# One-bank accumulator units, and three of eight key tiles of the full layers' values as float32r pairs split on GpSimd, with a new order of the work

**Profiler page.** How to read it: one execution, slowest core, us unless ns; L and a number is a source line. 1 busy time by engine, 2 the same in 40 slices (tenths; PEclk the granted TensorE clock), 3 DMA queues, 4 the chain that set the end, 5 groups by cost and what they waited for, 6 DMA issues and landing times.

```text
span 1369.7 us, 21765 instructions
## 1 busy us (share of the span) xinstructions
PE 1280.9 (94%) x8800; PEld 1008.7 (74%) x8800; DVE 807.0 (59%) x1758; ACT 578.6 (42%) x911; POOL 213.7 (16%) x262
## 2 busy tenths in 40 slices
PE   6879889999999999999999999999999999999897
PEld 5758777667688766667788767778787777767686
DVE  3534456596637765765767477666567776655342
ACT  4324353254444534344543435435445343363341
POOL 0000000232212013002320121111120221222000
PEclk9989999999999999999999999999999999999999
DMA  5000020100002010000020111000020100000000
GB/s 191 1 1 0 1 58 21 24 20 7 1 1 47 2 24 13 12 1 1 1 47 2 40 47 24 2 1 1 1 47 2 24 19 22 17 2 16 16 1 31
DMA packets 20610, 27.04 MB, mean 20 GB/s; under 512 B 3488, under 2 KB 14240, under 8 KB 20512
## 3 DMA queue, kind: packets, MB, share of 16 engines
q1 hardware_dynamic: 20512, 25.66, 6.7%
HBM read 8.61 MB, written 4.19 MB: 9 GB/s over the span
## 4 chain that ended last, share of the span: by engine, by line
PE 85%; DVE 7%; ACT 4%; issue 2%; POOL 1%; DMA 1%; SPq 1%; ACTq 0%; DVEq 0%
PE ring L799 28%; PE ring L852 24%; PE ring L1103 9%; PE ring L1084 5%; PE ring L1067 5%; PE ring L843 5%; PE ring L1001 1%; PE ring L880 1%; DVE part_max L1682 1%; PE ring L1036 1%; PE ring L1071 1%; ACT probs L1165 1%; ACT cprobs L1315 1%; PE ring L830 1%; ACT probsT L1173 1%
## 5 line engine op out<-in xcount | busy, mean ns | idle before, releaser
L852 PE MATMUL ring<-probsT,vt 128*128 128x256 f32 x1536 | 357.7, 384 | 17.8 <-ACT probsT L1173 15.6
L852 PEld LDWEIGHTS ring<-probsT,vt 128*128 128x128 f32 x1536 | 288.2, 192 | 64.6 <-ACT probsT L1173 18.3
L1315 ACT ACTIVATE cprobs<-ring 128x1024 f32<-128x1024 f32 (+1 forms) x160 | 149.8, 939 | 230.6 <-PE ring L1084 229.8
L1165 ACT ACTIVATE probs<-ring,neg_max 128x1024 f32<-128x1024 f32 x96 | 107.0, 1115 | 175.9 <-DVE neg_max L1394 122.4
L1682 DVE TENSOR_REDUCE part_max<-ring 128x2 f32<-128x1024 f32 (+2 forms) x112 | 126.9, 1145 | 64.0 <-PE ring L1067 42.7
L1067 PE MATMUL ring<-ks,qs 96*128 96x512 f32 (+3 forms) x384 | 107.4, 378 | 8.4 <-ACT cprobs L1315 2.9
L1173 ACT COPY probsT<-ring 128x512 f32<-128x512 f32 x192 | 101.5, 592 | 22.5 <-PE ring L843 22.5
L1084 PE MATMUL ring<-qs,ks 98*128 98x512 f32 x288 | 106.4, 441 | 4.0 <-DVE part_max L1682 1.6
L1393 DVE TENSOR_REDUCE shift_max<-ring 128x1 f32<-128x1024 f32 x64 | 78.2, 1223 | 54.1 <-PE ring L799 49.2
L799 PE MATMUL ring<-h_hi,q_hi 128*128 128x512 f32 x256 | 106.7, 417 | 1.9 <-ACT cprobs L1315 0.8
L843 PE MATMUL ring<-consts,probs 128*128 128x128 f32 x768 | 102.0, 277 | 0.8 <-ACT probs L1165 0.8
(11 more groups left out here) (226 smaller groups left out, 2170.0 us busy)
## 6 DMA issues: line engine op xcount, KB each, us to landing
qs<-q_hi SPq DMA_DIRECT2D x32, 128.0 KB, 2.3
qs<-q_hi SPq DMA_DIRECT2D x64, 64.0 KB, 2.0
x<-x_dram SPq DMA_DIRECT2D x3, 1024.0 KB, 6.3
qs<-q_lo SPq DMA_DIRECT2D x16, 128.0 KB, 2.3
qs<-max_rows SPq DMA_DIRECT2D x128, 2.0 KB
qs<-q_lo SPq DMA_DIRECT2D x32, 64.0 KB, 2.0
out_dram<-z SPq DMA_DIRECT2D x4, 512.0 KB, 2.8
out_dram<-x SPq DMA_DIRECT2D x4, 512.0 KB, 2.8
```

What stands on the lines that cost most here:

```text
L852: last = mm(o[:, ct * QUARTER:(ct + 1) * QUARTER], vt[:, j, ct * P:(ct + 1) * P], probsT[:, qi % (NQ - 1), j, :], start=j == 0, stop=j == ...
L1165: A(probs[:, ti % 2, :], flat(full_name(l, b, ("s", ti))), ACT.Exp, bias=neg_max[:, ti:ti + 1], accum_out=row_sum[:, ti:ti + 1]).then_inc( ...
L1315: A(causal_probs(step, n), heads(name)[:, :, 0:n], ACT.Exp).then_inc(read_done[chain[name], "act"], 1)
```

**Old kernel.**

| | before |
|---|---|
| time, median of 3 runs | 1380.72 us (1375.98 to 1381.16) |
| the profiled execution | 1371.4 us, span 1369.7 us |
| TensorE (PE) busy | 1280.9 us, 94% of the span |
| VectorE (DVE) busy | 807.0 us, 59% |
| ScalarE (ACT) busy | 578.6 us, 42% |
| GpSimd (POOL) busy | 213.7 us, 16% |

**Reference program.**

```python
# L0 and, after a group norm, with an output projection, L1 and L3 (n = 1024, c = 256)
attn = jax.nn.softmax(jnp.einsum('bnm,bmj->bnj', Q, K), axis=-1)
out = jnp.einsum('bcj,bij->bci', V, attn).reshape(b, c, h, w)
return gamma[0] * out + x
...
# L2, causal, 8 heads of 32
sim = jnp.einsum('bhid,bjd->bhij', q, k)
sim = jnp.where(causal, neg, sim)
attn = jax.nn.softmax(sim, axis=-1)
out = jnp.einsum('bhij,bjd->bhid', attn, v)
av = _ln(out + xs, ln2_g, ln2_b)
ff = _ln(_ln(av, ff_ln1_g, ff_ln1_b) @ ff_w1 + ff_b1, ff_ln2_g, ff_ln2_b)
y = jax.nn.gelu(ff, approximate=False) @ ff_w2 + ff_b2 + av
```

**Patch.** Two-bank units are made one-bank ones, except the scores of the full layers, the queries and keys of L0 and the wide row maxima: the token transposes (`xt` becomes `xta` and `xtb`), the normed transposes (`xn`), the queries (`q`, `q2`), the exponents of the causal part (two parts of two heads) and the values. `probsT` has two quarters in place of three. For the key tiles 0 to 2 (`PAIRED`) GpSimd makes float32r pairs of the values (once in each pass of a layer) and of the turned probabilities (for each of the eight query tiles), the low parts written over the float32 data; `full_values` does the key tiles 3 to 7 in float32 and then the three split ones as pairs. The order strings of all engines are new. The reciprocal of the causal sums is transposed in the place of its result.

```diff
@@ -39,41 +39,45 @@
 
 ORDER = {
     "PE": (
-        "0Fc4gF02F4Fh02Fe670Fe235F740FFF1F375F407FFF1F03456FFF707FFF01F350F2F4602F456F012F456FFF0F723F567FFF0cF76540F"
...
+        "0Fc4F670F2F45g0F723F5g70F23e6FFF0F723F5g07FFF1F03456FFF707FFF076F54731F5F0743125F703F125F704FFF1F035F740FFF1"
...
@@ -94,6 +98,9 @@
 LN_SLOTS = 4
+
+
+PAIRED = 3
 def ahead(n):
...
@@ -120,9 +127,10 @@
         if l == "L0":
-            out = [("q", 0), ("k", 0), ("v", 0), ("s", 0), ("s", 1), ("v", 1), ("s", 2)]
+            out = [("q", 0), ("k", 0), ("v", 0), ("v", 1), ("s", 0), ("s", 1), ("v", 2), ("v", 3), ("s", 2)]
         else:
-            out = [("gn", 0), ("q", 0), ("v", 0), ("v", 1), ("s", 0), ("s", 1), ("q", 1), ("v", 2), ("v", 3), ("s", 2)]
+            out = [("gn", 0), ("q", 0)] + [("v", i) for i in range(TPH)] + [("s", 0), ("s", 1), ("q", 1)]
+            out += [("v", i) for i in range(TPH, NT)] + [("s", 2)]
         out += turn(0) + [("s", 3)] + turn(1) + [("s", 4)] + turn(2) + [("o", 0), ("s", 5)] + turn(3)
...
@@ -166,9 +174,9 @@
     if k == 0:
-        ahead = [("xn", 1)] + max_events(2) + [("shift", 2)]
+        ahead = [("xna", 1), ("xnb", 1)] + max_events(2) + [("shift", 2)]
     elif k == 1:
-        ahead = [("q2", 1)] + max_events(3) + [("shift", 3), ("kv", 1)]
+        ahead = [("q2a", 1), ("q2b", 1)] + max_events(3) + [("shift", 3), ("kv", 1)]
     elif k == 2:
...
@@ -179,7 +187,12 @@
 def opening():
-    return [("xn", 0), ("q2", 0), ("kv", 0), ("vt", 0)] + max_events(0) + max_events(1) + [("shift", 0), ("shift", 1)]
+    return [("xna", 0), ("xnb", 0), ("q2a", 0), ("q2b", 0), ("kv", 0), ("vt", 0)] + max_events(0) + max_events(1) + [("shift", 0), ("shift", 1)]
+
+
+def tokens(hf):
+
+    return [("xta", hf), ("xtb", hf)]
 def causal_schedule():
...
@@ -191,7 +204,7 @@
         for jt in range(TPQ * (qi + 1)):
-            base.append(("exp", k, jt, step))
+            base += [("exp", k, jt, step, part) for part in exponent_parts(k, jt)]
             if len(pending) == LAG:
...
@@ -248,7 +261,10 @@
     for n, e in full_events(scores_early):
-        out.append((full_name(*FULL[n], e), "act" if e[0] in ("s", "t", "v") else "dve", 1 if e[0] in ("gn", "o", "t") else 2))
+        l, b = FULL[n]
+        for u in (("qa", e[1]), ("qb", e[1])) if l != "L0" and e[0] == "q" else (e,):
+            wide = e[0] == "s" or l == "L0" and e[0] in "qk"
+            out.append((full_name(l, b, u), "act" if e[0] in ("s", "t", "v") else "dve", 2 if wide else 1))
     return out
...
@@ -256,9 +272,7 @@
         return 1 if e[-1] == 2 and e[5] - e[4] <= P else 2
-    if e[0] == "exp":
-        return 1 if queries(e[1], e[2]) <= P else 2
-    return 2 if e[0] in ("xt", "xn", "q2") else 1
+    return 1
 def causal_units():
...
@@ -289,6 +303,11 @@
             if e[0] not in NO_UNIT]
+
+
+def exponent_parts(k, jt):
+
+    return (2,) if queries(k, jt) <= P else (0, 1)
 def queries(k, jt):
...
@@ -416,7 +435,7 @@
         KIB = 1024
-        r_x, r_y, r_z, r_h, r_g, r_v, r_p, r_t = (region(k) for k in (8, 8, 8, 16, 16, 8, 8, 24))
+        r_x, r_y, r_z, r_h, r_g, r_v, r_p, r_t = (region(k) for k in (8, 8, 8, 16, 16, 11, 8, 22))
         r_xs, r_an, r_c, r_s, r_f, r_q2, r_ks = (region(k) for k in (8, 8, 12, 16, 8, 16, 4))
...
@@ -426,10 +445,13 @@
         ks0 = shared("ks0", [P, N], r_g + 4 * KIB, F32R)
-        vt = shared("vt", [P, NT, C], r_v)
+
+        vt, vt_lo = (shared(n, [P, NT, C], r_v, d) for n, d in (("vt", F32), ("vt_lo", F32R)))
+        vt_hi = shared("vt_hi", [P, PAIRED, C], r_v + 8 * KIB, F32R)
         probs = shared("probs", [P, 2, N], r_p)
         h_full = shared("h_full", [P, CT, N], r_h + 8 * KIB)
-        probsT = shared("probsT", [P, NQ - 1, NT, QUARTER], r_t)
+        probsT, probsT_lo = (shared(n, [P, 2, NT, QUARTER], r_t, d) for n, d in (("probsT", F32), ("probsT_lo", F32R)))
+        probsT_hi = shared("probsT_hi", [P, 2, PAIRED, QUARTER], r_t + 16 * KIB, F32R)
         def gn_stats(l, b):
...
@@ -542,6 +562,7 @@
         diag_masked = sem("diag_masked")
+        pair_step, vt_split, probs_split = sem("pair_step"), sem("vt_split"), sem("probs_split")
         split_step = sem("split_step")
...
@@ -619,6 +640,12 @@
             return slot(name).rearrange("p b (s n) -> p (b s) n", n=HALF * width[name] // 4)
+        def part_heads(part):
+            return slice(0, 4) if part == 2 else slice(2 * part, 2 * part + 2)
+
+        def exponent_tiles(name, n):
+            return slot(name)[:, 0, :].rearrange("p (s n) -> p s n", n=n)
+
         def two_tiles(name):
...
@@ -701,14 +728,32 @@
             pool.wait_ge(setup, 2)
+            def pair(hi, lo, src, step):
+                pool.tensor_copy(hi, src).then_inc(pair_step, 1)
+                pool.wait_ge(pair_step, step)
+                return pool.tensor_tensor(lo, src, hi.bitcast(F32), ALU.subtract)
+
+            def pieces(l):
+                return ([("gn", 0)] if l != "L0" else []) + [("v", 0)] + [("t", ti) for ti in range(NT)]
+
             def full_chain():
-                n = 0
-                for l, b in FULL:
-                    if l == "L0":
-                        continue
-                    n += 1
-                    pool.wait_ge(gn_var_ready, n)
-                    pool.tensor_tensor(gn_rstd[:, :], gn_var[:, :], half_neg[:, 0:CT], ALU.pow).then_inc(gn_rstd_ready, 1)
+                start = {("gn", 0): ("t", 5)}
+                for n, (kind, ti) in full_order(pieces, {"L0": {}, "L1": start, "L3": start}):
+                    l, b = FULL[n]
+                    if kind == "gn":
+                        pool.wait_ge(gn_var_ready, normed(n))
+                        pool.tensor_tensor(gn_rstd[:, :], gn_var[:, :], half_neg[:, 0:CT],
+                                           ALU.pow).then_inc(gn_rstd_ready, 1)
+                    elif kind == "v":
+                        wait_read(pool, full_name(l, b, ("v", (PAIRED - 1) // 2 if l == "L0" else PAIRED - 1)))
+                        paired = slice(0, PAIRED)
+                        pair(vt_hi[:, :, :], vt_lo[:, paired, :], vt[:, paired, :],
+                             n * (NT + 1) + 1).then_inc(vt_split, 1)
+                    else:
+                        wait_read(pool, full_name(l, b, ("t", 2 * ti)))
+                        at = (slice(None), ti // 2 % 2, slice(0, PAIRED), slice((ti % 2) * P, (ti % 2 + 1) * P))
+                        pair(probsT_hi[at], probsT_lo[at], probsT[at],
+                             n * (NT + 1) + ti + 2).then_inc(probs_split, 1)
                     yield
...
@@ -844,24 +889,28 @@
                 last.then_inc(filled["f"], 1)
-            def full_values(l, b, qi):
+            def full_values(l, b, n, qi):
                 wait_read(pe, full_name(l, b, ("t", 4 * qi + 3)))
                 o = open_unit(full_name(l, b, ("o", qi)))[:, 0, :]
                 for ct in range(CT):
-                    for j in range(NT):
-                        last = mm(o[:, ct * QUARTER:(ct + 1) * QUARTER], vt[:, j, ct * P:(ct + 1) * P],
-                                  probsT[:, qi % (NQ - 1), j, :], start=j == 0, stop=j == NT - 1)
-                        if ct == CT - 1 and j == NT - 1:
-                            last.then_inc(filled["f"], 1)
-                        if j % TPH == TPH - 1:
-                            yield
+                    own, cs = o[:, ct * QUARTER:(ct + 1) * QUARTER], slice(ct * P, (ct + 1) * P)
+                    for j in range(PAIRED, NT):
+                        mm(own, vt[:, j, cs], probsT[:, qi % 2, j, :], start=j == PAIRED, stop=False)
+                    yield
+                    if ct == 0:
+                        pe.wait_ge(vt_split, n + 1)
+                        pe.wait_ge(probs_split, n * NT + 2 * qi + 2)
+                    last = product(own, [([w[:, j, cs] for w in (vt_hi, vt_lo)],
+                                          [p[:, qi % 2, j, :] for p in (probsT_hi, probsT_lo)]) for j in range(PAIRED)],
+                                   first=False)
+                    if ct == CT - 1:
+                        last.then_inc(filled["f"], 1)
+                    yield
             def keyed_values(l, b, i):
                 o = open_unit(full_name(l, b, ("v", i)))
-                for n in range(2):
-                    ts = slice((2 * i + n) * P, (2 * i + n + 1) * P)
-                    last = product(o[:, n, 0:C + 2], [([s[:, c, ts] for s in h], [u[:, c, :] for u in wvo[l]])
-                                                      for c in range(CT)])
+                last = product(o[:, 0, 0:C + 2], [([t[:, c, i * P:(i + 1) * P] for t in h], [u[:, c, :] for u in wvo[l]])
+                                                  for c in range(CT)])
                 last.then_inc(filled["f"], 1)
...
@@ -873,19 +922,19 @@
                 pe.wait_ge(h_hi, 2 * n + 1)
-                o = open_unit(full_name(l, b, ("q", 0)))
-                for m in range(CT):
+                for m, u in enumerate(("qa", "qb")):
```

(186 more changed lines are left out.)

68 lines of the change are left out of this document (29 added, 39 removed).

**Predicted.** TensorE was taken to bound the kernel, busy 1280.9 of 1369.7 us. From 1380.7 us, 23 came off for its shorter stream and 0 for units and order: 1358 us, 8 times in 10 within 1343 to 1372.

**Outcome.** Run time went down by 2.7%.

The changed kernel takes 1341.34 us (median of 4 runs, 1339.46 to 1342.26) against 1379.01 us for the kernel before in the same runs: ratio 0.9727, 95% interval 0.9702 to 0.9751, 37.7 us less. The profiled execution has a span of 1340.4 us.

What follows compares the result with a forecast made beforehand.

Steps and rivals of the forecast that it cites:

- Units and order act on TensorE's 89 idle us: One-bank units and new order act on TensorE's idle time: 10 us won to 12 lost, likeliest nothing or a little won.
- The split reads: One-bank units split some ScalarE and VectorE reads in two, costing a few tenths of a microsecond each.
- 288 float32 matmuls at 0.438 us become 864 float32r ones at 0.12: Full layers' values product, three of eight key tiles: 126 us replaced by 102 to 104, TensorE's stream 22 to 24 shorter.
- GpSimd's 225 us are off the path: GpSimd's rounding and subtracting for 96 query tiles and 12 value sets adds an estimated 225 us, off the path.
- the five full-precision tiles cover a pair: In the values product five full-precision tiles come first, 2.2 us, and cover a split's 1.9 us on GpSimd.
- The strongest way to slower: In-order GpSimd delays masks, norms, head splits; fewer probsT buffers delay turns: 0.4 us at 96 tiles, 1396 us; slower 0.05.
- The second half: With one probsT buffer fewer, the turns wait too; part of the 0.4 us lost at each of 96 tiles.

**Why the prediction missed.**

The forecast was faster, which held, with 1358 us in a range of 1343 to 1372 us. The measured 1341.34 us lies 1.7 us below the range, and the gain of 37.7 us is over half as much again as the forecast 23.

**The main cause of the outcome is two gains of like size: 19.9 us from the new units and order, 17.5 us from the split.** With the split undone and all else kept the kernel took 1358.8 us, against 1378.65 us before (median of 14 runs) and 1341.34 us with everything. The forecast had the second gain and put the first at nothing.

- *Units and order act on TensorE's 89 idle us; anything from 10 us won to 12 lost, likeliest nothing or a little. This is the step that failed.* They won 19.9 us without the split, and the forecast had nothing for them. One-bank units in the old order took 1370.5 us, 8.2 us less than before; the new order took another 11.7 us off. Between the profiles of these two kernels, which differ in the order alone, TensorE's idle time fell from 84.1 to 74.3 us and its busy time from 1284.3 to 1281.8: the order's gain is mostly shorter waits. For the units the traces show less: TensorE's idle time was 88.8 us in the profile before and 84.1 with one-bank units. The rest may be the clock. The forecast priced waits as idle time alone, and a wait can also be followed by a lower clock: the timed runs before had a median granted clock of 0.981, those with one-bank units 0.984 to 0.985, those with units and order 0.989 to 0.990. A mean of 0.981 over 1377 us is 2 x 0.019 x 1377 = 52 us at 1.2 GHz, a mean of 0.99 over 1357 us is 27 us; if TensorE is busy all of that time it loses half of it, 26 against 14 us. That is an estimate, and an upper one. The split reads cost less than the few tenths of a microsecond each that were forecast: with one-bank units ScalarE has 216 instructions more and is busy 592.2 us in place of 578.6, 0.06 us for each. Which of the units' separate readers gave their 8.2 us was not tried.
- *288 float32 matmuls at 0.438 us become 864 float32r ones at 0.12, 22 to 24 us off TensorE's stream.* The mechanism was right and the size a little high: a quarter product went from 7.01 to 6.56 us, 21.6 us over 48, and between the profiles without and with the split in the new order TensorE's busy time falls from 1281.8 to 1261.6 us, 20.2 us. Its idle time rises from 74.3 to 78.8 us. Of the stream's 20 to 22 us, 17.5 reached the end.
- *GpSimd's 225 us are off the path.* The size was near (197.6 us). The place was wrong as a general statement and right for this order. That the five full-precision tiles cover a pair held: no trace shows TensorE waiting for one. In the old order the split alone took 1374.66 us, a gain of 4.0 us; with GpSimd's pairs left out, and TensorE doing the same passes on constants, it took 1355.27 us, a gain of 25.1 against 1380.38 us for the kernel before in the same runs. So in the old order GpSimd's work gives back 19 to 21 us, though the engine is busy only 30% of the time. In the new order leaving it out makes no clear difference, 1341.06 against 1341.34 us.
- *The strongest way to slower: GpSimd works in order, so splits delay what TensorE waits for, and with one `probsT` buffer fewer the turns wait too.* The first half is real. With the split alone in the old order VectorE waited 16.6 us for `gn_rstd`, GpSimd's small piece of the group norm, where it had waited 1.7, and TensorE 7.0 us for `hn_lo`, which stands behind it in VectorE's queue, where it had waited 2.6. One such wait of TensorE, of 4.42 us, was followed by 4 us at a mean granted clock of 0.61. Between the profiles with and without GpSimd's pairs TensorE's idle time differs by 13.6 us (104.0 and 90.4) and its busy time by 8.2 (1271.2 and 1263.0). The second half does not show: TensorE's waits for ScalarE's copies to `probsT` were 15.6 us before and 15.6 with the split alone, and ScalarE waited 22.5 and 19.0 us before them. With the whole change the wait for `gn_rstd` is 4.4 us, and TensorE's waits for GpSimd itself are 0.4 and 0.2 us.

The parts do not add. In the old order the split's 4.0 and the units' 8.2 us are 14.9 us together (1363.8 us), which is within the noise of their sum. But the order is worth 11.7 us without the split and 22.5 with it. That fits the cost of GpSimd's queue, 19 to 21 us in the old order and none that is clear in the new one; with one-bank units in the old order this cost was not measured. Two things stay open. The new order was not run on two-bank units. And in the old order GpSimd's new pieces stand where ScalarE's copies ended in the trace of before. A better placement in an otherwise old order was not tried, so the 19 to 21 us are the cost of that placement. The change's own chain puts `gn_rstd` behind the pair of the sixth query tile in either order.

**What to carry to other kernels.**

When TensorE's stream is the limit, price a change of its form from start-to-start distances, and then ask for each helper engine not how busy it is but what stands behind the new piece in its queue while it waits. A search over the order is a change of its own: measure it with the other parts undone, and count TensorE's waits twice, as idle time and as the lower clock that can follow them.

**What the runs showed of the hardware.**

- A float32 matmul with 128 x 128 weights and 256 moving columns took 0.43 us in a stream, the float32r form 0.12 us: 3.6 to 1. The rows are of TensorE in the changed kernel:

```profile
1297.53 0.28 PE L844 MATMUL ring<-probsT_hi,vt_lo 128*128 128x256 f32 x1
1297.65 2.32 PE L898 MATMUL ring<-probsT,vt 128*128 128x256 f32 x10
```

  Five matmuls, 10 records, take 2.32 us; less the 0.16 us by which a row's 0.28 us is longer than the 0.12 us distance that makes 2.16 us, 0.43 each. So three passes on pairs are quicker than the one full-precision instruction, 0.36 against 0.43 us. The Trainium skill, "FP8 and Floating Point Precision", section TensorE Precision Notes, gives true FP32 four passes through the array (the fourth is low times low). The rows are near that, 3.6 in place of 4; the cost in time is from the rows.
- VectorE's scaling of the probabilities, which reads and writes SBUF, got slower with GpSimd's added work, and a maximum over PSUM did not. The groups of VectorE after:

```profile
L1442 DVE TENSOR_REDUCE shift_max<-ring 128x1 f32<-128x1024 f32 x64 | 78.3, 1223 | 54.7 <-PE ring L844 50.6 <-ACT probs L1218 2.5 <-issue 1.1
L1450 DVE TENSOR_SCALAR probs<-probs,row_inv 128x1024 f32<-128x1024 f32 x96 | 77.3, 805 | 3.4
```

  Without the split these two were 1223 and 764 ns, and with the split but GpSimd's pairs left out 1223 and 763 ns. The Trainium skill, "SBUF — State Buffer", section "SBUF: two separate sides", has VectorE and GpSimd share one pair of SBUF ports: a GpSimd operation, or one of VectorE's that needs the pair, holds it for the whole instruction, and the other waits. These rows fit it; no row shows the ports themselves. All of VectorE's busy time grew by 14.8 us over the kernel without the split (803.0 to 817.8). In this order that costs nothing that is clear of the noise: with GpSimd's pairs left out it is 802.8 us, and the kernel took 1341.06 us against 1341.34.
